# A Mamba and ternary feed-forward layer on eight cores: quantized rows, weight signs, residual and last output projection rescheduled

## What was changed

In the x projection, the rounding of quantized rows is split in two steps of the list: ScalarE's scaling and VectorE's first rounding run one step ahead, and the second rounding and the rescale, which moves from ScalarE to VectorE, run at the start of the step. The transposes take four banks instead of two and two token tiles in turn instead of one for each kind; in a step one half of a tile's transposes follows the first x part and the other half the x projection. Evictions of x run one step later on ScalarE. Signs made beside the x projection go from 24 to 50, and fewer are made in the early slots.

The copies of x into the output are dropped: the first partial result of every output block is stored plainly, and x is added by 16 accumulating DMAs during the fifth feed-forward chunk. All eight feed-forward chunks now come before the output projection. The second half of the output projection, before 16 slotted items ("ob") and 16 tail items ("oc") of 8 matmuls a block each, is now one tail of 16 items with 16 matmuls a block, 64 an item.

```diff
-EARLY_SIGNS = 24
+EARLY_SIGNS = 50
...
-for k in range(7):
+for k in range(8):
     ITEMS += ffn(k)
-ITEMS += [("oa", p, m) for p in range(2) for m in range(16)] + ffn(7)
-ITEMS += [("ob", 0, m) for m in range(16)] + [("oc", 0, m) for m in range(16)]
+ITEMS += [("oa", p, m) for p in range(2) for m in range(16)] + [("ob", 0, m) for m in range(16)]
...
+        elif n == TAIL:
+            out += [(n + a, 2 * h + s) for h in range(2) for a in range(2) for s in range(2)]
+            n += 2
...
     if g < 64:
-        d = EARLY_SIGNS + (5 * (g + 1)) // 4
+        d = EARLY_SIGNS + (g + 1) * 61 // 64
+    elif g < 97:
+        d = EARLY_SIGNS + 61 + (3 * (g - 63)) // 2
     elif g < 112:
-        d = EARLY_SIGNS + 80 + 2 * (g - 63)
+        d = EARLY_SIGNS + 110 + 2 * (g - 96)
     else:
-        d = EARLY_SIGNS + 176 + (3 * (g - 111)) // 2
+        d = 192 + (7 * (g - 111)) // 5
...
-PART_AT = {("q", t): (4, 5, 6, 7, 12, 13, 14, 15)[t] for t in range(8)}
+PART_AT = {("q", t): (5, 6, 7, 8, 13, 14, 15, 16)[t] for t in range(8)}
...
-PART_AT |= {("q", 8 + t): KDI + (4, 5, 6, 7, 12, 13, 14, 15)[t] for t in range(8)}
+PART_AT |= {("q", 8 + t): (33, 34, 35, 36, 39, 40, 41, 42)[t] for t in range(8)}
...
-            b = 2 + k % 2 if k < 16 else 3
+            b = k % 4 if k < 16 else 3
...
# SyncE, in the first 64 slots
-                if g % 4 == 3 and g // 4 < 16:
-                    e.dma_start(out=outT[:, g // 4, :], in_=xcol[g // 4]).then_inc(S["init"], 16)
...
# GpSimd
             def accumulate(x):
...
-                if x == 0:
+                if EV_BEFORE[x] is None:
+                    e.dma_start(out=dst, in_=stage_of(x)).then_inc(s_acc[x % 2], 16)
+                else:
+                    stored(e, s_acc, EV_BEFORE[x])
                     e.wait_ge(S["init"], 16 * KD)
...
+            def add_residual(m):
+
+                stored(e, s_acc, EV[INDEX["dn", 3, m], 0])
+                e.dma_start(out=outT[:, m, :], in_=xcol[m], accum_op=ALU.add).then_inc(S["init"], 16)
...
+                if kind == "gu" and a == 4 and m % 2 == 0:
+                    add_residual(m // 2)
...
# TensorE, the x projection
-                for k, (nn, s) in enumerate(subs_now(n)):
...
-                    for b in todo[k:k + 1]:
-                        transposes(b)
                     part(nn, s)
+                    if k == 0:
+                        for b in todo[:1]:
+                            transposes(b)
                 if n >= 2:
                     x_proj(n - 2)
+                for b in todo[1:]:
+                    transposes(b)
...
# VectorE
-            def quantize(tt):
+            def round_rows(tt):
                 t = tln[tt % 2]
                 e.wait_ge(S["tq"], tt + 1)
                 e.tensor_scalar(t, t, MAGIC, MAGIC + 127.0, ALU.add, ALU.min).then_inc(S["q1"], 1)
+
+            def quantize(tt):
                 e.wait_ge(S["q1"], tt + 1)
...
+                q = write_tile(("q", tt))
+                e.tensor_scalar(q, tln[tt % 2], MAGIC - 128.0, MAGIC, ALU.max, ALU.subtract).then_inc(S["q2"], 1)
+                e.wait_ge(S["q2"], tt + 1)
+                e.tensor_scalar(q, q, stt(5, tt), None, ALU.mult).then_inc(S["rq"], 1)
...
# ScalarE
-            def rescale(tt):
-                e.wait_ge(S["q2"], tt + 1)
-                e.activation(xqtok, xqtok, AF.Copy, scale=stt(5, tt)).then_inc(S["rq"], 1)
...
-                evict_x(n)
                 if n >= 1:
-                    silu_x(n - 1)
+                    evict_x(n - 1)
+                for part_ in PARTS_OF_STEP.get(n - 1, []):
+                    evict_transposed(2 * PART_INDEX[part_] + 1)
+                if n >= 2:
+                    silu_x(n - 2)
```

More of the change, by code:

```diff
@@ L95, in subs_now @@
         return [(n, 1)]
+    if n == TAIL:
+        return [(n, 0), (n, 1), (n + 1, 0), (n + 1, 1), (n, 2), (n, 3)]
+    if n == TAIL + 1:
+        return [(n, 2), (n, 3)]
     return [(n, s) for s in range(SUBS[ITEMS[n][0]])]
@@ L101 @@
 EV_LIST = []
[L102 to L105, removed]
+for n, s in order_of_subs():
+    kind = ITEMS[n][0]
+    if kind == "dn" or kind in ("oa", "ob") and s % 2 == 1:
+        EV[n, s // 2] = len(EV_LIST)
+        EV_LIST.append((n, s // 2))
+TAIL_EV = EV[TAIL, 0]
 def ev_place(e):
@@ L129, with accumulate_hooks @@
 EV_BEFORE = ev_before()
+def accumulate_hooks():
+    out = {}
+    for e, (n, s) in enumerate(EV_LIST):
+        over = SUB_AT[n, 0 if ITEMS[n][0] == "dn" else 2 * s + 1]
+        first = next((k for k in range(4, len(ITEMS)) if DONE[k - 4] >= over), len(ITEMS))
+        out.setdefault(first, []).append(e)
+    return out
+ACCUMULATE_AT = accumulate_hooks()
 def ev_wide(e):
@@ L166, in bank_table @@
             b = 2 * (n % 2) + s
-        elif kind in ("oa", "ob", "oc") and s % 2 == 1:
+        elif kind in ("oa", "ob") and s % 2 == 1:
             b = bank[n, s - 1] + 1
-        elif kind in ("oa", "ob", "oc"):
+        elif kind in ("oa", "ob"):
             b = min((0, 2), key=lambda x: max(order.index(x), order.index(x + 1)))
@@ L215 @@
 PARTS += [("n", t) for t in range(8, 16)] + [("q", t) for t in range(8, 16)]
-PART_AT = {("q", t): (4, 5, 6, 7, 12, 13, 14, 15)[t] for t in range(8)}
-PART_AT |= {("n", 8 + t): (16, 17, 18, 19, 21, 22, 23, 24)[t] for t in range(8)}
-PART_AT |= {("q", 8 + t): KDI + (4, 5, 6, 7, 12, 13, 14, 15)[t] for t in range(8)}
+PART_AT = {("q", t): (5, 6, 7, 8, 13, 14, 15, 16)[t] for t in range(8)}
+PART_AT |= {("n", 8 + t): (17, 18, 19, 20, 22, 23, 24, 25)[t] for t in range(8)}
+PART_AT |= {("q", 8 + t): (33, 34, 35, 36, 39, 40, 41, 42)[t] for t in range(8)}
 PART_INDEX = {part: k for k, part in enumerate(PARTS)}
@@ L224, with sign_steps @@
 MM_AT = {t: t if t < 4 else t + 4 for t in range(8)}
-MM_AT |= {8 + t: KDI + (t if t < 4 else t + 4) for t in range(8)}
-SCALE_CHAIN_AT = {3: 0, 11: 1, KDI + 3: 2, KDI + 11: 3}
+MM_AT |= {8 + t: 26 + t for t in range(8)}
+SCALE_CHAIN_AT = {3: 0, 11: 1, 29: 2, 33: 3}
 NORM_CHAIN_AT = {16: 2, 21: 3}
+NORM_CHAIN_B_AT = {21: 2, 24: 3}
+def sign_steps():
+    out, n = {}, 0
+    for step in range(N_X):
+        if step < 17:
+            k = 1 if 1 <= step <= 13 else 0
+        elif step in (28, 29, 30, 31, 32, 37, 38):
+            k = 1
+        else:
+            k = 0 if step < 43 else 2 if step % 2 and step < 61 else 1
+        out[step] = list(range(n, n + k))
+        n += k
+    return out, n
+SIGNS_OF_STEP, _n = sign_steps()
+assert _n == EARLY_SIGNS, _n
+FIRST_SIGNS = 13
+SECOND_SIGNS_AT = 28
 TILES_OF_BN = {n: [t for t in BN_AT if BN_AT[t] == n] for n in range(N_X)}
 TILES_OF_MM = {n: [t for t in MM_AT if MM_AT[t] == n] for n in range(N_X)}
[L232 to L242, removed]
+Q_SLOT = 2
 X_SLOT = {("x", 0): (0, 1), ("x", 1): (2, 0), ("z", 1): (2, 0), ("z", 0): (1, 0), ("oa", 0): (2, 0), ("oa", 1): (1, 2)}
@@ L260 @@
 add_load(2, "q", 0, SUB_AT[INDEX["z", 1, 31], 0])
-for k in range(1, 7):
+for k in range(1, 8):
     add_load(2, "q", k % 4, DONE[INDEX["gu", k - 1, 31]])
-add_load(2, "yg", 0, DONE[INDEX["gu", 6, 31]])
-add_load(0, "yg", 1, DONE[INDEX["dn", 6, 15]])
-add_load(1, "yg", 2, DONE[INDEX["dn", 6, 15]])
+add_load(2, "yg", 0, DONE[INDEX["gu", 7, 31]])
+add_load(0, "yg", 1, DONE[INDEX["dn", 7, 15]])
+add_load(1, "yg", 2, DONE[INDEX["dn", 7, 15]])
 add_load(2, "yg", 3, SUB_AT[INDEX["oa", 0, 15], 0])
[L267 to L271, removed]
+add_load(0, "yb", 0, DONE[INDEX["oa", 1, 9]])
+add_load(3, "yb", 1, DONE[INDEX["oa", 1, 11]])
+add_load(1, "yb", 2, SUB_AT[INDEX["oa", 1, 15], 0])
+add_load(2, "yb", 3, SUB_AT[INDEX["oa", 1, 15], 1])
 def load_hooks():
@@ L286, in loaded @@
 def loaded(k):
-    return sum(2 if LOADS[i][1] in ("yb", "yc") else 1 for i in range(k + 1) if LOADS[i][0] == LOADS[k][0])
+    return sum(1 for i in range(k + 1) if LOADS[i][0] == LOADS[k][0])
 NEEDS = {}
@@ L294 @@
     NEEDS[INDEX[part[:3]], part[3]] = k
-for k in range(7):
+for k in range(8):
     NEEDS[INDEX["gu", k, 0], 0] = 4 + k
-for part, k in ((("oa", 0, 0, 0), 11), (("oa", 0, 0, 1), 12), (("oa", 1, 0, 0), 13), (("oa", 1, 0, 1), 14),
-                (("gu", 7, 0, 0), 15), (("ob", 0, 0, 0), 16), (("ob", 0, 0, 2), 17), (("oc", 0, 0, 0), 18),
-                (("oc", 0, 0, 2), 19)):
+for part, k in ((("oa", 0, 0, 0), 12), (("oa", 0, 0, 1), 13), (("oa", 1, 0, 0), 14), (("oa", 1, 0, 1), 15),
+                (("ob", 0, 0, 0), 16), (("ob", 0, 0, 1), 17), (("ob", 0, 0, 2), 18), (("ob", 0, 0, 3), 19)):
     NEEDS[INDEX[part[:3]], part[3]] = k
@@ L440, in t_bank, with token_tile @@
         def t_bank(k):
-            b = 2 + k % 2 if k < 16 else 3
+            b = k % 4 if k < 16 else 3
             return PY[:, b * T:(b + 1) * T].bitcast(BF16)
+        def token_tile(part):
+            return xb[:, PART_INDEX[part] % 2, :]
         def x_slot(s, k):
@@ L451, in p_unit @@
         def p_unit(k, u):
-            return x_slot(p_slots(k)[u // 16], u % 16)
+            return x_slot(u // 16, u % 16)
         def stage_of(e):
@@ L519, in signs @@
```

(107 more changed lines are left out.)

44 lines of the change are left out of this document (15 added, 29 removed).

## The computation

```python
xn = _layernorm(x, axis=-1)
x = x + mamba(xn) + ffn(xn)

# mamba: D_INNER = 4096, D_STATE = 16, DT_RANK = 128
x, z = split(in_proj(xn))                  # the x and z projections
x = silu(causal_conv4(x) + conv_b)
dt_lo, B, C = split(x_proj(x))
delta = softplus(dt_proj(dt_lo) + dt_b)
h = h * exp(delta * A) + delta * B * x     # scan over the tokens, 16 states
y = (sum(h * C) + x * D) * silu(z)
out = out_proj(y)                          # 4096 -> 2048

# ffn: H = 8192
xq = clip(round(s * norm(xn)), -128, 127) / s      # s = 127 / max|norm(xn)| of a row
p = silu(xq @ sign(W_g).T) * (xq @ sign(W_u).T)
out = p @ sign(W_d).T
```

## Baseline

| what | value |
|---|---|
| time, median of 3 runs | 5473.32 us (5418.66 to 6030.76) |
| profiled execution: its own time, its span | 5491.46 us, 5489.9 us |
| PE busy | 4812.8 us (88%) |
| DVE busy | 4206.0 us (77%) |
| ACT busy | 3300.6 us (60%) |
| DMA traffic | 946.90 MB, mean 172 GB/s |
| one item matmul (L829), mean | 391 ns, 18144 of them |
| one scan (L1029), mean | 4419 ns, 512 of them |
| one sign (L1208), mean | 1045 ns, 384 of them |

### One profiled run, no edit

How to read it: one execution, slowest core, us unless ns; L and a number is a source line. 1 busy time by engine, 2 the same in 40 slices (tenths; PEclk the granted TensorE clock), 3 DMA queues, 4 the chain that set the end, 5 groups by cost and what they waited for, 6 DMA issues and landing times.

```text
span 5489.9 us, 64096 instructions; the slowest of 8 cores (5384.1 to 5489.9 us)
## 1 busy us (share of the span) xinstructions
PE 4812.8 (88%) x21504; PEld 2117.0 (39%) x21504; DVE 4206.0 (77%) x2421; ACT 3300.6 (60%) x3068; POOL 565.7 (10%) x925
## 2 busy tenths in 40 slices
PE   4677696777888879999999999999999998999988
PEld 2233242333333334343444444444444444444333
DVE  5555445666688769989989989999999988999740
ACT  3444446777799859969969836546546433464322
POOL 0001010000000010010010010010110111101122
PEclk9888798888999989999999999999999999999777
DMA  5556588898987886796796473453453489635688
GB/s 148 115 124 127 110 176 212 198 212 199 199 233 231 233 220 208 220 251 207 223 247 211 139 211 121 132 137 108 136 147 120 136 174 198 151 113 145 142 161 127
DMA packets 328640, 946.90 MB, mean 172 GB/s; under 512 B 47872, under 2 KB 113152, under 8 KB 318592
## 3 DMA queue, kind: packets, MB, share of 16 engines
q0 software_dynamic: 132480, 422.64, 36.5%
q1 hardware_dynamic: 195840, 520.16, 30.7%
HBM read 787.33 MB, written 268.04 MB: 192 GB/s over the span
## 4 chain that ended last, share of the span: by engine, by line
PE 51%; DMA 20%; ACT 13%; issue 8%; DVE 7%; SPq 1%; ACTq 0%; DVEq 0%; POOL 0%; POOLq 0%
PE PG L829 45%; DMA guf<-early 6%; DMA zsp<-stage 5%; PE PY L879 5%; DMA dnf<-early 4%; ACT early L1208 3%; ACT dA L1273 2%; DMA outT<-early 1%; DMA outT<-stage 1%; ACT L1225 1%; DVE xb L1024 1%; DVE xb L1029 1%; ACT L1273 1%; DVE mid L993 1%; ACT early L1252 1%
## 5 line engine op out<-in xcount | busy, mean ns | idle before, releaser
L829 PE MATMUL PG<-big,ring 128*128 128x512 bf16 x18144 | 4203.9, 391 | 299.5 <-ACT stage L1218 132.2
L829 PEld LDWEIGHTS PG<-big,ring 128*128 128x128 fp8e4 (+1 forms) x18144 | 1803.4, 100 | 2591.6 <-issue 677.4
L1029 DVE TENSOR_TENSOR_SCAN xb<-dA,xb 128x2048 bf16<-128x2048 f32 x512 | 2262.4, 4419 | 462.6 <-ACT dA L1273 461.8
L1273 ACT ACTIVATE dA<-mid,a_sb 128x2048 f32<-128x2048 bf16 x512 | 1023.4, 2000 | 30.8 <-DVE xb L1029 26.0
L1038 DVE TENSOR_TENSOR xb<-xb,tab 128x2048 bf16<-128x2048 bf16 x512 | 623.1, 1217 | 0.1
L879 PE MATMUL PY<-xb,identb 128*128 128x512 bf16 x2048 | 530.2, 387 | 81.4 <-DVE xb L1038 80.6
L1239 ACT ACTIVATE stage<-PG 128x512 f32<-128x512 f32 (+1 forms) x176 | 125.1, 711 | 754.8 <-PE PG L829 556.7
L1225 ACT ACT_TABLE_LOAD x256 | 328.4, 1283 | 359.9 <-PE PG L829 357.6
L1208 ACT ACTIVATE early<-early 128x1024 fp8e4<-128x1024 f32 x384 | 395.4, 1045 | 193.0 <-DMA dnf<-early 101.3
L1024 DVE TENSOR_TENSOR xb<-mid,tab 128x2048 bf16<-128x2048 bf16 x384 | 464.5, 1210 | 5.9 <-DVE mid L1008 5.9
L1273 ACT ACT_TABLE_LOAD x320 | 410.6, 1283 | 7.6 <-DVE xb L1029 1.9
(11 more groups left out here) (81 smaller groups left out, 1808.8 us busy)
## 6 DMA issues: line engine op xcount, KB each, us to landing
early<-wgu SPq DMA_DIRECT2D x256, 512.0 KB, 6.7
ring<-guf POOLq DMA_DIRECT2D x256, 512.0 KB, 5.0
ring<-win POOLq DMA_DIRECT2D x128, 512.0 KB, 8.6
early<-wd SPq DMA_DIRECT2D x128, 512.0 KB, 6.1
ring<-dnf POOLq DMA_DIRECT2D x128, 512.0 KB, 6.2
guf<-early SPq DMA_DIRECT2D x256, 128.0 KB, 7.0
mid<-xsp SPq DMA_DIRECT2D x64, 512.0 KB, 7.2
outT<-stage POOLq DMA_DIRECT2D x128, 256.0 KB, 6.8
```

Source lines behind the costliest of these rows:

```text
L829: mm = e.matmul(out, w[:, o + k * 128:o + (k + 1) * 128], rhs[k], start=(k == 0), stop=(k == len(rhs) - 1))
L1029: e.tensor_tensor_scan(xb[:, g % 4, :], dA[:, g % 2, :], xb[:, g % 4, :], 0.0, ALU.mult, ALU.add).then_inc(S["scan"], 1)
L1273: e.activation(dA[:, g % 2, :], delta[:, i % 2, :], AF.Exp, scale=a_sb[:, i % KDI, s:s + 1]).then_inc(S["exp"], 1)
```

## On the chip

The kernel now needs 6.7% less time.

The change made the kernel faster: 5081.31 us median of four runs (5077.88 to 5083.83) against 5418.66, 5440.29 and 5473.32 us for the kernel before (mean 5444.09), a ratio of 0.9333 with a 95% interval of 0.9274 to 0.9392.

What follows compares the result with a forecast made beforehand. Bounds were TensorE's wait for the rescale in the x projection, DMA engines in the z stage and TensorE in later slots. Minus 140, 70, 110 and 35, plus 115 in the tail, gave minus 240 us: 5235 us, range 5130 to 5360.

Steps and rivals of the forecast that it cites:

- x projection: Most of TensorE's 168.1 us wait for the rescale goes, some returns as waits for evictions: minus 140 us.
- first 64 slots: z stage, DMA engines 90% busy: copies of x and a fifth of its signs leave, 1.3 us from each of 54 slots, minus 70 us.
- matmuls out of the later slots: Half of the last projection, 512 matmuls at about 0.22 us, leaves slots where TensorE is the limit: minus 110 us.
- slots beside the old output halves: These slots ran at 11 us because evictions waited for accumulating stores: minus 35 us.
- tail: After the last scan, 1024 matmuls instead of 512, at 0.27 us plus 10 us for the gate, make 285 us: plus 115 us.
- the last link of a chain: x projection: ScalarE does the rescale last in a chain across three engines, and transposes of quantized rows wait 168.1 us for it.
- the earlier start of the chain: x projection: the chain starts a step earlier, one of three changes expected to remove most of the wait, within minus 140 us.
- the waits for evictions of transposes: x projection: some of the 168.1 us wait was expected to return as waits for evictions, within minus 140 us.
- a clock of 0.77: Tail after the last scan: TensorE's clock taken for the 1024 matmuls, with TensorE alone setting the pace at 0.27 us each.
- the 16 accumulations of x are free: The copies of x come back as accumulations where the DMA share is 0.53, counted as free.
- ScalarE has room for 26 more signs: Beside the x projection, 26 more signs of 1.05 us each fit, since ScalarE is about half idle there.

## Looking back

### Why the prediction was right in direction and wrong in size

The kernel was forecast to gain 240 us (5235 us, 5130 to 5360) and gained 363 (5444 us in the mean before, 5081 after), 380 by the eight-core means of the profiled executions; the measured 5081 us lie below the range. The forecast counted down from 5475 us, which explains 31 us of that distance. Measured parts are differences of eight-core means, in brackets those of cores 0 to 3, whose clock was not lowered in the execution before.

| part | forecast | measured |
|---|---|---|
| x projection | -140 | -210 (-197) |
| first 64 slots | -70 | -115 (-100) |
| slots 64 to 112 | no term | -48 (-48) |
| matmuls out of the later slots | -110 | -20 and -40 (-26 and -40) |
| slots beside the old output halves | -35 | -31 (-27) |
| tail | +115 | +82 (+85) |

**The main cause, and the steps that failed.** Two terms were sized too small: the x projection, by 57 to 70 us, and the first 112 slots, by 78 to 93. Two misses the other way partly cancel: the later slots gave some 50 us less than forecast, and the tail cost some 30 less. The largest single cause of the gain is the new order of the work in a step of the x projection, 148 us. The prediction said that the transposes of quantized rows waited 168.1 us for the rescale as the last link of a chain, and that most of this would go and some return: 140 us. The chain had been read from its last link. It was a ring through three engines: the matmuls of an item, their eviction, the Silu, the scaling of a row tile, two roundings, the rescale, the tile's transposes and only then the next item. It went round in 20.2 us a step. With the old order of transposes, evictions and rounding put back and all else new, the first scan came at 807 us in place of 659: this order is 148 of the 210 us, even with the rescale at 0.75 us on VectorE. The rescale moved back to ScalarE cost 45 us, and the earlier start of the chain, which the prediction named first, cost nothing when it was taken away (5081.27 us against 5081.31). The 62 us between 807 and the 869 of before were not taken apart; the rescale is 1.25 us shorter in 16 steps, 20 us by estimate, and the start below makes 23.

**Little came back as new waits, and the pause cost more than its length.** Of the 168.1 us of waits 18.2 remained, and the small x projection waits 24.6 us for the Silu in place of 10.4; the waits for evictions of transposes, which were forecast to grow, stayed at 8 us. After a pause the 16 next matmuls took 5.4 us in place of 3.6; by estimate 16 steps of that are 28 us, and most of them went as well. The granted clock from 120 to 240 us was 0.80 before and 0.97 after. TensorE: Matmul & The Clock Gate in the Trainium skill says under "What's actually happening" that activity releases the array's throttle and that an idle array starts at half clock; this trace agrees, with matmuls 0.43 us apart right behind a pause and 0.22 us apart later. The forecast also had no term for the start: the first Silu of the x projection began at 90.9 us before and at 66.6 after.

**The first 112 slots.** The prediction took 70 us from 64 slots for the copies of x and a fifth of the signs that leave them. These slots and the next 48 lost 163. With the copies, the 26 signs and SyncE's old order (signs ahead of the store of z) all put back, 153 of the 163 returned; one at a time they returned 46, 53 and 25. The prediction missed the order of the store, counted the signs for 64 slots where they were thinned out for 112, and had no term for what these cost together. The chain that fits the waits is this: ScalarE's Silu of z waits for a store, the store stood behind a wait for a sign, and the sign's load stood in a crowded DMA queue. That wait was 130.9 us before, 27.1 us after and 132.1 us with all three back. DMA: Bandwidth & Descriptors in the Trainium skill says under "Issuing engines are not separate DMA queues" that transfers of all issuing engines end on the same 16 DMA engines and interleave. The trace agrees: with only the copies put back, which SyncE issues, the weights that GpSimd issues landed after 10.5 us on core 7 in place of 8.3.

**The tail and the later slots.** Half a projection, 512 matmuls, left the slots; at 0.22 us each the prediction took 110 us from them. Slots 112 to 480 gave 60 and the last ones 31, together less than the 145 that had been forecast for both. For the tail it took a clock of 0.77 from one core and expected 115 us more. That clock belonged to two cores of that one execution, 6 and 7: on core 4 the old tail ran at 0.94 and took 162 us against 184, on cores 0 and 1 at 0.92 and 0.93, and the new tail runs at 0.97. At 0.216 us each its 1024 matmuls are, by estimate, 221 of its 255 us. The added 512 cost 82 us, less than 0.22 us each, since the old tail had been held by its stores. The net of this part is nothing: with the old cut put back the kernel took 5067 and 5071 us, level with the 5081 of the full change.

**What held.** The forecast that the 16 accumulations of x are free in the fifth feed-forward chunk held: slots 248 to 480 took 1810 us with them and 1809 without. So did the forecast that ScalarE has room for 26 more signs: with 24 signs in place of 50 the first scan came only 5 us earlier.

### What to carry to other kernels

A wait names its last link. Before pricing a chain, follow one step in order of time until an engine and an item return: if it closes, what opens it is the order in each engine's program, and making one link shorter or starting it earlier gives little. Where an engine's store stands behind another engine's wait in one queue, look at the order of that queue together with its load: with both and the signs put back the slots lost 153 us, apart 124. And read a clock from several cores before using it as a price.

### What the runs showed of the hardware

- Cores of one die ran the same stretch at different clocks: in the old tail 0.77 on core 7 and 0.94 on core 4, and with the rescale back on ScalarE 0.83 to 0.86 in the tail of cores 0, 1, 6 and 7 and 0.96 to 0.98 on cores 2 to 5. On core 7 eight matmuls of 512 columns began every 2.10 us (0.262 us each) for tens of microseconds with hardly a pause; in the old tail put back into the new kernel it was 1.725 us (0.216 us each). No run here shows what sets it.
- A tile of 128 x 2048 in bf16, scaled by a value for each partition, took 0.75 us on VectorE and 2.00 us on ScalarE. VectorE: DVE Perf Modes in the Trainium skill gives about 0.69 us for such a size at its fourfold rate, under "Side-by-side: where the cycles go for N=2048 bf16"; the trace is 8% above.
- Accumulating stores of 512 KB paced the old tail: 36 evictions in 173 us, one every 4.8 us, with TensorE's 16 matmuls for each taking 3.5 us (16 at 0.216 us).
